# Scatter-adds issued in pairs, and a second row buffer for the remaining inverse counts, in a two-layer graph network kernel

**Profiler page.** The page is one execution under the profiler, slowest core; times in us unless marked ns, Lnnn a source line. Parts: engine busy times, 40 slices in busy tenths (PEclk is TensorE's granted clock), DMA queues, the critical chain, the costliest instruction groups (busy, mean ns, idle before and its releaser), DMA issues.

```text
span 5279.9 us, 73268 instructions
## 1 busy us (share of the span) xinstructions
PE 3861.6 (73%) x16470; PEld 3019.0 (57%) x16471; DVE 2425.7 (46%) x8619; ACT 1506.3 (29%) x3776; POOL 3163.9 (60%) x3309
## 2 busy tenths in 40 slices
PE   2555565556555554899999478898898989888886
PEld 1434444444444433566666257777777777777675
DVE  6455555555555555222222445454455454454421
ACT  3433343434333433222222012122122122122221
POOL 5777777777777773000000377777777777777344
PEclk9777777777766776999999689999999999999898
DMA  6344444444444443111111534434434344343233
GB/s 201 113 129 129 136 129 128 120 137 128 128 136 123 129 124 93 68 75 72 72 72 76 179 109 118 116 114 116 117 115 118 112 118 116 115 117 116 57 56 44
DMA packets 250544, 589.69 MB, mean 112 GB/s; under 512 B 60345, under 2 KB 113091, under 8 KB 243750
## 3 DMA queue, kind: packets, MB, share of 16 engines
q0 software_dynamic: 159744, 423.83, 28.5%
q1 hardware_dynamic: 70376, 139.85, 7.2%
q10 hardware_dynamic: 20000, 21.50, 1.2%
HBM read 499.61 MB, written 85.34 MB: 111 GB/s over the span
## 4 chain that ended last, share of the span: by engine, by line
PE 35%; POOL 22%; issue 18%; DVE 9%; DMA 7%; DVEq 6%; ACT 3%; ACTq 0%; POOLq 0%; SPq 0%
POOL G L295 22%; PE bank L461 10%; PE bank L1127 7%; PE bank L1170 4%; DMA out_dram<-G,S 3%; PE bank L1111 3%; PE bank L1100 3%; PE bank L1159 3%; DMA G<-table,idx_slot 2%; DVE acc L364 1%; ACT G L315 1%; PE bank L1050 1%; DVE S L332 1%; PE bank L1063 1%; DVE dst_hot L544 1%
## 5 line engine op out<-in xcount | busy, mean ns | idle before, releaser
L295 POOL DMA_INDIRECT G<-table,idx_slot x3136 | 2992.1, 954 | 1054.0 <-issue 971.1
L461 PE MATMUL bank<-G,S 128*128 128x264 f32 (+1 forms) x6272 | 1740.6, 434 | 502.6 <-ACT G L315 232.2
L461 PEld LDWEIGHTS bank<-G,S 128*128 128x128 f32 x6272 | 1331.8, 216 | 820.7 <-ACT G L315 280.0
L315 ACT ACTIVATE G<-G,edge_val 128x256 f32<-128x256 f32 x1568 | 665.9, 496 | 0.5 <-issue 0.5
L364 DVE SCALAR_TENSOR_TENSOR acc<-bank,marks_t,acc 128x264 f32 (+1 forms) x784 | 382.0, 487 | 589.6 <-PE bank L461 338.6
L710 POOL TENSOR_TENSOR ln_rs<-ln_ve,minus_half 128x2 f32<-128x2 f32 x50 | 34.8, 696 | 822.5 <-DVE ln_ve L1614 822.5
L1170 PE MATMUL bank<-wx,qh 128*128 128x256 f32 x2048 | 483.9, 391 | 5.0 <-DVE acc L1749 4.2
L1159 PE MATMUL bank<-qT,wx 128*128 128x256 f32 x2048 | 471.1, 384 | 0.0
L560 PE MATMUL bank<-inv_win,dst_hot 128*128 128x24 bf16 x1568 | 110.5, 186 | 489.9 <-DVE dst_hot L544 482.2
L335 DVE TENSOR_SCALAR S<-iota,lane_t,val_t 128x128 f32<-128x128 f32 x1568 | 440.5, 359 | 11.3 <-issue 3.8
L1170 PEld LDWEIGHTS bank<-wx,qh 128*128 128x128 f32 x2048 | 400.0, 197 | 65.3 <-issue 8.1
(11 more groups left out here) (286 smaller groups left out, 3388.3 us busy)
## 6 DMA issues: line engine op xcount, KB each, us to landing
table<-Y SPq DMA_DIRECT2D x200, 256.0 KB, 2.0
G<-table,idx_slot POOLq DMA_INDIRECT x3136
wx<-dst_dram SPq DMA_DIRECT2D x45, 1024.0 KB
wx<-in_W ACTq DMA_DIRECT2D x16, 512.0 KB, 15.4
wx<-in_x SPq DMA_DIRECT2D x5, 1280.0 KB, 13.4
table<-acc SPq DMA_DIRECT2D x5, 1280.0 KB, 10.3
x_dram<-wx SPq DMA_DIRECT2D x25, 256.0 KB, 2.2
dst_hot<-x_dram SPq DMA_DIRECT2D x25, 256.0 KB, 2.9
```

The source lines that it names most:

```text
L295: pool.indirect_dma_start(G[:, k, j, 0:D], None, table[:, :], bass.IndirectOffsetOnAxis(ap=idx_slot[:, k, j:j + 1], axis=0),).then_inc(gat ...
L315: last = nc.scalar.activation(G0[:, k, j, 0:D], G0[:, k, j, 0:D], ACT.Copy, scale=edge_val[:, bass.ds(g * 4 + j, 1)])
L461: mm = pe.matmul(bank[k % BANKS][:, 0:width], S[:, k % HOTS, j, :], G[:, k, j, 0:width], start=(j == 0), stop=(j == 3))
```

**Old kernel.**

| what | us |
|---|---|
| time, median of 3 (lowest, highest) | 5291.99 (5284.34 to 5294.64) |
| the profiled execution, its span | 5281.7, 5279.9 |
| GpSimd busy: indirect gathers of both layers (L295) | 2992.1 in 3136, mean 0.954 each |
| GpSimd idle ahead of the gather at 3010.21, its ring full | 37.69 |
| start of the first add of the tail, end of the last | 5051.18, 5270.63 |
| TensorE: end of the last product of the tail | 5244.02 |

**Reference program.**

```python
x = x + gnn0(layernorm(x), src, dst, edge_weight)        # layer 0
x = x + ffn0(layernorm(x))
seg = dst * R + edge_type                                # layer 1: mean over (node, relation)
sums = segment_sum(xn[src], seg); cnt = segment_sum(ones, seg)
mean = (sums / maximum(cnt, 1)).reshape(n, R, fin)
x = x + relu(einsum('nri,rio->no', mean, W) + xn @ W_root + bias)
probs = softmax(xf @ gate_w + gate_b); top2_vals, top2_idx = top_k(probs, 2)
for e in range(8):                                       # we: the gate of expert e, 0 if not chosen
    out += we[:, None] * (gelu(xf @ w1[e] + b1[e]) @ w2[e] + b2[e])
x = x + out
```

**Modification.** In the routed tail GpSimd waits once for the two adds of the tile before and then issues both adds and both gathers; empty slots of the second half point to a second block of 128 padding rows, for which `out` and `q_dram` grow by 128 rows and ScalarE makes one more store of each. For the inverse counts that remain, `dst_rest` holds two turns of rows (over `S1` and `qh`); SyncE loads the first before the last table stores and each later one when its half is free, and VectorE no longer waits for the table's stores before these turns. The four small loads (`gw` to `b2e`) now stand behind the row loads.

```diff
@@ buffers
-            S1 = sb("S1", [P, HOTS, 4, P], F32, last)
-            dst_rest = S1[:, :, :, :].rearrange("p k j d -> p (k j d)").bitcast(I16)
+            rest_at = sb("rest_at", [P, 2 * TE // 2], F32, last)
+            S1 = rest_at[:, 0:TE // 2].rearrange("p (k j d) -> p k j d", k=HOTS, j=4)
+            qh = rest_at[:, TE // 2:].rearrange("p (s f t) -> p s f t", s=2, f=KF)
+            dst_rest = rest_at[:, :].bitcast(I16)
...
+        def rest_rows(eng, j, at=0, size=TE):
+            half = rest_half[eng.engine]
+            eng.reg_sub(half, j, inverse_reg[eng.engine])
+            eng.reg_mod(half, half, 2)
+            return dst_rest[:, bass.ds(eng.snap(half, min_val=0, max_val=1) * TE + at, size)]
...
-                v.tensor_scalar(dst_hot[:, k % 2, :], rows[:, k * GE:(k + 1) * GE], marks_t[:, k, 2:3], None,
+                v.tensor_scalar(dst_hot[:, k % 2, :], rows(k * GE, GE), marks_t[:, k, 2:3], None,
                                 ALU.is_equal).then_inc(s["inv_hot"], 1)
...
@@ gpsimd, tiles of the tail
                     pool.wait_ge(s["yo_ready"], m * JU + (u + 3)).then_inc(s["pool_passed"], 1)
+                    if not (first and u == 0):
+
+                        pool.wait_ge(s["added_out"], m * (32 * JU) + 32 * u).then_inc(s["pool_passed"], 1)
                     for t in range(2):
-                        if not (first and u == 0 and t == 0):
-
-                            pool.wait_ge(s["added_out"], m * (32 * JU) + (32 * u + 16 * t)).then_inc(s["pool_passed"], 1)
                         add_rows(u, t)
-                        if not last or u + LEAD < JU:
-                            if t == 0:
-
-                                pool.wait_ge(s["tile_idx_in"], m * JU + (u + LEAD + 1)).then_inc(s["pool_passed"], 1)
+                    if not last or u + LEAD < JU:
+
+                        pool.wait_ge(s["tile_idx_in"], m * JU + (u + LEAD + 1)).then_inc(s["pool_passed"], 1)
+                        for t in range(2):
                             gather_rows(u + LEAD, t)
...
@@ sync
+            first = sp.snap(inverse_reg[sp.engine], min_val=0, max_val=TURNS)
+            with sp.If(first < TURNS):
+
+                sp.wait_ge(s["f2_ps"], NB)
+                load_rows(sp, sp.snap(inverse_reg[sp.engine], min_val=0, max_val=TURNS - 1), dst_rest[:, 0:TE])
             store_table(NB - 1)
 
             for r in range(4):
                 sp.wait_ge(y_out[r], 16 * (NT + 1))
+            sp.wait_ge(s["root_ps"], NT)
+            with sp.If(first + 1 < TURNS):
+                with sp.Fori(first + 1, TURNS) as j:
+
+                    rows = rest_rows(sp, j)
+
+                    sp.wait_ge(s["rows_in"], j * 16).then_inc(s["sp_passed"], 1)
+
+                    sp.wait_ge(s["rows_free"], j)
+                    load_rows(sp, j, rows)
             sp.dma_start(gw[:, :, :], gate_w.rearrange("(k p) n -> p k n", p=P)).then_inc(s["last_in"], 16)
...
-            sp.wait_ge(s["root_sb"], NT + 2)
-            inverse_rest(sp, lambda j: inverse_turn_sp(sp, j, dst_rest))
...
@@ scalar
+            def store_spill_q():
+                act.dma_start(q_dram[NP:NP + P, :], q[:, 1, :]).then_inc(s["q_out"], 16)
+
+            def store_spill_rows():
+                act.dma_start(out[NP:NP + P, :], acc[:, NT - 1, 0:D]).then_inc(s["o_out"], 16)
...
@@ vector, after the middle stage
+            dve.drain().then_inc(seg[1]["mm"], RINGS[1])
+            dve.drain().then_inc(seg[1]["added"], BANKS)
+            inverse_rest(dve, lambda j: inverse_turn_dve(dve, j, lambda at, size: rest_rows(dve, j, at, size), True))
+            dve.drain()
+            dve.reg_mov(extra_dve, 0)
             for r in range(4):
                 dve.wait_ge(y_out[r], 16 * (NT + 1))
-
-            dve.drain().then_inc(seg[1]["mm"], RINGS[1])
-            dve.drain().then_inc(seg[1]["added"], BANKS)
-            inverse_rest(dve, lambda j: inverse_turn_dve(dve, j, dst_rest, True))
-            dve.drain()
-            dve.reg_mov(extra_dve, 0)
             dve_first_hots(1)
```

More of the change, by code:

```diff
@@ L62, in gnn_ffn_two_layers @@
     x2_dram = nc.dram_tensor("x2_dram", (NP, D), F32, kind="Internal").ap()
-    q_dram = nc.dram_tensor("q_dram", (NP, D), F32, kind="Internal").ap()
+    q_dram = nc.dram_tensor("q_dram", (NP + P, D), F32, kind="Internal").ap()
     range_dram = nc.dram_tensor("range_dram", (NG, 2), I32, kind="Internal").ap()
@@ L129, in gnn_ffn_two_layers @@
         lane1 = sb("lane1", [P, 1])
-        spill = sb("spill", [P, 1])
+        spill = sb("spill", [P, 2])
         live = sb("live", [P, 2])
@@ L212, in gnn_ffn_two_layers @@
             qT = sb("qT", [P, 2, KD, TOK], F32, last)
-            qh = sb("qh", [P, 2, KF, TOK], F32, last)
             gw = sb("gw", [P, KD, NE], F32, last)
@@ L274, in gnn_ffn_two_layers @@
             "cw_ready cwT_ps cwT_sb bias_ps u1_ps u1_sb u2_ps u2_sb o_ready o_out "
-            "pool_passed "
+            "pool_passed sp_passed "
             "q_out picks_ready rank_ps hot_ready lists_ps sums_out plan_ready total_ps "
@@ L477, in some_wide, with load_rows @@
             return eng.snap(wide_reg[eng.engine], min_val=0, max_val=SPAN + NT)
+        def load_rows(sp, j, rows):
+            sp.dma_start(rows, dst_dram.rearrange("(a g) -> a g", a=1)[:, bass.ds(j * TE, TE)].to_broadcast([P, TE])
+                         ).then_inc(s["rows_in"], 16)
         def inverse_turn_sp(sp, j, rows):
             sp.wait_ge(s["rows_free"], j + 1)
-            sp.dma_start(rows, dst_dram.rearrange("(a g) -> a g", a=1)[:, bass.ds(j * TE, TE)].to_broadcast([P, TE])
-                         ).then_inc(s["rows_in"], 16)
+            load_rows(sp, j, rows)
[4 more added lines that the diff above has]
+            return dst_rest[:, bass.ds(eng.snap(half, min_val=0, max_val=1) * TE + at, size)]
         def inverse_turn_dve(dve, j, rows, wide=False):
@@ L514, in wide_group @@
                         dve.drain()
-                        v.tensor_scalar(dst_hot[:, 0, :], rows[:, bass.ds(k * GE, GE)], tile_base[:, bass.ds(t, 1)],
+                        v.tensor_scalar(dst_hot[:, 0, :], rows(k * GE, GE), tile_base[:, bass.ds(t, 1)],
                                         lane_f[:, :], ALU.subtract, ALU.is_equal).then_inc(s["wide_hot"], 1)
@@ L670, in gnn_ffn_two_layers @@
                        (("pe", nc.tensor), ("dve", nc.vector), ("sp", nc.sync))}
+        rest_half = {e.engine: e.alloc_register(f"rest_half_{n}") for n, e in (("dve", nc.vector), ("sp", nc.sync))}
         range_regs = [nc.vector.alloc_register(f"range_dve{n}") for n in range(2 * RINGS[1])]
@@ L684, in _ @@
                                               (tile_base, P, NT, 0, 0), (lane_i, 0, 1, 0, 1),
-                                              (lane_f, 0, 1, 0, 1), (lane1, 0, 1, 1, 1), (spill, 0, 1, NP - P + 1, 1),
+                                              (lane_f, 0, 1, 0, 1), (lane1, 0, 1, 1, 1), (spill, P, 2, NP - P + 1, 1),
                                               (slot_col, 1, SLOTS, -SLOTS, 0), (tile_j, 1, JT, 0, 0),
@@ L714, in _ @@
             pool_gather(pool, 1)
-            pool.wait_ge(s["q_out"], 16 * NB)
+            pool.wait_ge(s["q_out"], 16 * (NB + 1))
             def gather_rows(u, t):
@@ L748, in _ @@
                     gather_rows(u, t)
-            pool.wait_ge(s["o_out"], 16 * NB)
+            pool.wait_ge(s["o_out"], 16 * (NB + 1))
             tiles(0, first=True)
@@ L852, in _ @@
                 load_x2(b, True)
-            sp.wait_ge(s["o_out"], 16 * NB)
+            sp.wait_ge(s["o_out"], 16 * (NB + 1))
             sp.wait_ge(s["added_out"], 32 * JT)
@@ L1005, in _ @@
             store_q(NB - 1)
+            store_spill_q()
             hidden(ND - 1, 6)
@@ L1011, in _ @@
             store_routed(NS - 1, NB - 1)
+            store_spill_rows()
             def first_product(m, u):
@@ L1505, in _ @@
                                    4: [lambda: inverse_counts(b)]},
-                        lambda j: inverse_turn_dve(dve, j, dst_turn))
+                        lambda j: inverse_turn_dve(dve, j, lambda at, size: dst_turn[:, at:at + size]))
             dve.drain()
@@ L1900, in _ @@
             grow_lists(NS - 1, bank[3])
-            v.tensor_scalar(empty[:, :], lists[:, 0, :], 0.0, spill[:, :], ALU.is_equal, ALU.mult)
+            for t in range(2):
+                v.tensor_scalar(empty.rearrange("p (c t) -> p c t", t=2)[:, :, t],
+                                lists[:, 0, :].rearrange("p (c t) -> p c t", t=2)[:, :, t],
+                                0.0, spill[:, t:t + 1], ALU.is_equal, ALU.mult)
             dve.drain()
@@ L2008 @@
         args.append(nc.dram_tensor(f"in_{name}", v.shape, _mybir.dt.from_np(v.dtype), kind="ExternalInput").ap())
-    out = nc.dram_tensor("out_0_dram", (NP, D), _mybir.dt.float32, kind="ExternalOutput").ap()
+    out = nc.dram_tensor("out_0_dram", (NP + P, D), _mybir.dt.float32, kind="ExternalOutput").ap()
     gnn_ffn_two_layers(nc, *args, out)
```

**Estimate beforehand.** The prediction took the serial scatter-adds to set the tail's end and bare row loads to delay layer 1's start: 5292 - 21 - 24 + 1, near 5248 us, range 5236 to 5266.

**After the run.** The kernel now needs 0.93% less time.

| what | before | after |
|---|---|---|
| time, median of 4 | 5291.69 us | 5243.74 us |
| ratio to before, 95% interval | | 0.9907, 0.989 to 0.9925 |
| span of the profiled execution | 5279.9 us | 5232.5 us |
| GpSimd idle with its ring full, at the start of layer 1 | 37.69 us | 18.33 us |
| first add of the tail to the end of the span | 228.7 us | 200.7 us |

A forecast was written before the change was run, and what follows sets the result against it.

The forecast's parts named there:

- Three of the terms: Routed tail about 21 us gained, start of layer 1 24 us gained, extra store before the tail perhaps 1 us given back.
- TensorE then sets the pace: Routed tail: GpSimd needs 6.4 us a tile and a pair lands in about 1.9 + 3.8 us, both under TensorE's 8.35.
- The feared rival: Routed tail: two adds in flight slow each other, a pair over 9.3 us; with other losses about 5300 us; slower 0.03.
- The size of the tail's gain: Routed tail: adds no longer follow one another at 9.3 us a tile, which removes about 21 us.
- the landing of the last add: End of the old routed tail: the last add ends at 5270.6, while TensorE is done at 5244.0.
- The forecast of the new end: End of the new routed tail: last tile scaled at about 5242, its pair landing near 5249.
- about 1 us for an extra store: Before the routed tail: the extra 128 KB store gives back perhaps 1 us.
- The start of layer 1: Four remaining turns of inverse counts: bare row loads of 32 us plus about 4 us of issues; 24 us gained.
- 7 us of the second load: Start of layer 1: second row load, issued near 2932 among the expert loads, stays bare for about 7 us.
- 1 us a turn for choosing the buffer's half: Start of layer 1: register arithmetic for the buffer's half costs VectorE perhaps 1 us a turn.
- The shift reached the end: Layer 1: its 1.25 us gathers on GpSimd carry any shift at its start to the end.

**Why the prediction was right.**

The forecast was 5248 us, from 5292 before; 5243.74 us was measured, from 5291.69. Both mechanisms were right: adds that no longer wait for one another, up to TensorE's pace, and row loads hidden behind the turns. Three of the terms were off in size, by 7 us one way and by 3.5 and 1 us the other, and that they offset each other in part is luck.

**The main cause: the tail's adds no longer wait for one another.** Before, the 48 indirect adds went out one after the other, each 3.8 us to land and some 0.85 us until the next. Issued in pairs they take 192.0 us from first to last issue, 220.2 before, and from the first add to the end the kernel is 28.0 us shorter, of 47.4 us in all. With only the wait between the two halves of a tile put back, the adds took 225.5 us and the kernel 5270.04 us, ratio 0.9975 to the kernel before (5283.91 us on that chip) in place of 0.9907. So putting it back takes away the whole gain of the tail, and some 5 us more, which the new order of adds and gathers costs when each add waits. The Trainium skill, "DMA: Bandwidth & Descriptors", section "Anatomy of one DMA — SWDGE (gpsimd) path", states that a DMA's fixed cost of about 2 us is mostly the confirmation that its last byte has landed. The trace fits it in length: 1.59 us of an add is GpSimd's issue, and the landing comes 2.2 us after that; how those 2.2 us divide between moving the rows and confirming them, no run here shows.

**TensorE then sets the pace, as forecast.** TensorE's tile takes 8.35 us and a tile's two adds took 9.3; after the change pairs start 8.35 us apart behind TensorE's product. The feared rival, two adds in flight that slow each other, did not come: the median landing is 3.8 us in both kernels.

**The size of the tail's gain was put too low, 21 us instead of 28.** The mis-sized step is the end of the old tail: the prediction, like the table of the profile before, took 5270.6 us for the landing of the last add, but that was the 47th. The chain of waits ends there with a piece of GpSimd's queue, while GpSimd's timeline has one more add:

```profile
5271.38 1.55 POOL L725 DMA_INDIRECT out_dram<-G,S  x1 [2.96 <-DMA out_dram<-G,S]
```

With 3.8 us to land, the old tail ended near 5275.2 us, 4.6 us later than reckoned. The forecast of the new end was close: 197.8 us from the first add to the last landing were implied, and it was about 195.8. The last pair starts 6.5 us behind the one before it and not 8.35. Against the gain stand 2.1 us that the stretch between the last gather of layer 1 and the first add became longer, forecast as about 1 us for an extra store. It is 112.4 us before and 113.4 to 114.8 in the five traces with the stores; which part of it the stores cost was not measured by itself.

**The start of layer 1 gave 20.5 us instead of 24.** The forecast took some 36 us of bare loads and issues ahead of them, left 7 us of the second load bare, and took off 1 us a turn for choosing the buffer's half; these terms make 25, and it counted 24. VectorE's waits for the row loads, 33.2 us, went away entirely; the 7 us for the second load, feared to queue among the expert weights, did not appear. With each later load held back until the turn before it was done, the turns waited 19.5 us instead of 5.1, and with the first load moved back behind the table's stores 10.67 instead of 1.81 us, so the second buffer is worth 14.3 and the early load 8.9 us (each from one trace). What is left of the change in waiting, some 3 us, was not tested by itself; the four small loads that no longer stand ahead of the first row load are a candidate. But VectorE's turns became dearer than reckoned in two ways. The loads of a turn's ranges into registers had hidden under the row loads and now stand bare, 6.9 us in all, and no term of the forecast held them; by luck they are as large as the 7 us kept for the second load. And the address arithmetic for the buffer's half, put at 1 us a turn, is about 2: the turns' work grew from 35.5 to 43.7 us, and with the half chosen once per turn it was 36.3 (the time of that variant, ratio 0.9907, did not change). Together: 33.2 - 6.9 - 8.2 = 18.1. From the first turn's marks to the first one-hot of layer 1 it is 72.1 us before and 54.5 after, so 0.5 us goes in small gaps, and a start 2.9 us earlier makes 20.5 us. Of that start 1.6 us is the wait for the table's stores that fell away, and 1.3 us is an earlier end of the stage ahead, which differs by 2.5 us among executions of the same program and counts as luck.

**The shift reached the end, as forecast.** Layer 1 goes at GpSimd's pace of 1.25 us a gather. From the first gather after its ring was full to the last it takes 1928.6 us before and 1927.6 after, so what was gained ahead of it arrived, to within the 2 us by which this stretch differs among the traces.

The sum in the traces: 20.5 at the start of layer 1, 1.0 on the way through it, -2.1 ahead of the tail and 28.0 in the tail make 47.4 us. The forecast had 24 - 1 + 21 = 44.

**What to carry to other kernels.**

Where indirect DMAs are issued one behind the landing of another, compare the serial pace with the period of the engine that feeds them; keeping two in flight paid down to that period here, from 9.3 to 8.35 us a tile. The change gave the empty slots of the two halves padding rows of their own, so that the two adds of a tile never have the same target; what shared targets would do, no run here shows. Before a wait is removed from the sum, ask what had been hiding under it: here 1.7 us of register loads a turn came to light with the row loads gone. And look for the last instruction in the timeline of its engine as well as in the chain: here the chain ended one add early, and 4.6 us of the gain were missed.

**What the runs showed of the hardware.**

- A compare on VectorE whose operand address is worked out from a register by a subtraction, a remainder and a product costs about 0.23 us more than one with a fixed address (7.4 us over 32 compares, none of it in the instructions' own times, which stay at 0.35 us).
- Two accumulating indirect DMAs of 128 rows each, issued some 1.9 us apart so that both are in flight, land as fast as one alone, 3.8 us median from issue to landing.
- A row load of 1 MB that is broadcast to all partitions took 14.0 us when it was issued 5.2 us behind the first of the expert weights, with four small loads just ahead of it, and 9.6 us until VectorE went on when it was issued 1.8 us behind it, without them; issued at 2976.6 and 2990.3 us, some 20 us and more after the last of the expert weights was issued (2956.8), it took 4.5 and 4.8 us. What of the 4.4 us between the first two is the place in the order and what the small loads, no run here shows.
